# Gate stage of a quantized feed-forward: a kept tile moves ahead of a high part, weight work is split over tiles, unread products are spread out

### Which function is being tuned?

```python
def act_qdq(x):                                  # one scale for the whole tensor
    scale = jnp.maximum(jnp.max(jnp.abs(x)) / qmax, 1e-12)
    return jnp.clip(jnp.round(x / scale), -qmax - 1.0, qmax) * scale
...
x = act_qdq(x)
up = act_qdq(x @ lpbq_dequant(w_up).T)           # 768 x 256, 4-bit blocks of 32
gate = act_qdq(x @ lpbq_dequant(w_gate).T)
sig = fixed_qdq_u16(jax.nn.sigmoid(gate))
gate = act_qdq(gate * sig)
o = act_qdq(gate * up)
return o @ lpbq_dequant(w_down).T
```

### What was edited?

In the gate stage ScalarE keeps tile 2c before it makes the high part of chunk c + 3. VectorE's work on the up and down weights, done after tiles 0, 2, 4 and 6, is cut into eight parts: after tiles 0 and 1 the largest values of each, after 3 the scales, after 4 and 6 the integers, after 5 and 7 the values. The 24 unread matmuls after o tile 12 become eight after each of the o tiles 11 to 15 and eight more behind the last transpose before the down stage (`over_partitions(pe, "ao")`), 48 in all.

```diff
--- before.py
+++ after.py
@@ -1261,7 +1261,7 @@
         def pieces_before(c):
             return sum(len(pieces_of(i)) for i in range(c))
 
-        WARM = 24
+        WARM = 8
 
         def down_at(c, bb, t):
 
@@ -1320,34 +1320,28 @@
                                                    winv[:, group[0][4]:group[0][4] + 1], bank_dst(group, 0)[0],
                                                    ALU.mult, ALU.subtract).then_inc(S["ff_lo"], 1)
 
-                def up_and_down(c):
-
-                    if c == 0:
-                        ff_largest(dve, 1)
-                    elif c == 1:
-                        ff_largest(dve, 2)
-                    elif c == 2:
+                def up_and_down(t):
+
+                    if t < 2:
+                        ff_largest(dve, t + 1)
+                    elif t == 3:
                         power(dve, 6, 8, 4, 7, 256)
                         times(dve, "unit_u", "step_x", wscale[:, W_UP:W_UP + 1])
                         least(dve, "unit_u", "least_u")
-                        ff_integers(dve, 1)
-                        ff_values(dve, 1)
-                    elif c == 3:
-                        ff_integers(dve, 2)
-                        ff_values(dve, 2)
+                    elif t in (4, 6):
+                        ff_integers(dve, t // 2 - 1)
+                    elif t in (5, 7):
+                        ff_values(dve, t // 2 - 1)
 
                 integers(1)
                 integers(2)
-                for c in range(CH):
-                    if c + 3 < CH:
-                        integers(c + 3)
-                    largest_gate(2 * c)
-                    up_and_down(c)
-                    if 0 <= 2 * c - LATE_T < len(late):
-                        late_low(2 * c - LATE_T)
-                    largest_gate(2 * c + 1)
-                    if 0 <= 2 * c + 1 - LATE_T < len(late):
-                        late_low(2 * c + 1 - LATE_T)
+                for t in range(TL):
+                    if t % 2 == 0 and t // 2 + 3 < CH:
+                        integers(t // 2 + 3)
+                    largest_gate(t)
+                    up_and_down(t)
+                    if 0 <= t - LATE_T < len(late):
+                        late_low(t - LATE_T)
                 wait(dve, "ag_r", TL)
                 nc.vector.tensor_reduce(col["ag"], amax[:, 0], X, ALU.max).then_inc(S["ared"], 1)
                 gathered(dve, "ag")
@@ -1466,11 +1460,13 @@
                         over_partitions(pe, "ag")
                 over_partitions(pe, "au")
                 over_partitions(pe, "ap")
-                if WARM:
-                    o_done(pe, 12)
+                for n in (11, 12, 13, 14, 15):
+                    o_done(pe, n)
                     for i in range(WARM):
                         nc.tensor.matmul(ps[:, 0, 0:2 * C], wdT[:, 0, 0, 0:128], wdT[:, 0, 0:2], start=True, stop=True)
                 over_partitions(pe, "ao")
+                for i in range(WARM):
+                    nc.tensor.matmul(ps[:, 0, 0:2 * C], wdT[:, 0, 0, 0:128], wdT[:, 0, 0:2], start=True, stop=True)
 
                 def down(c, bb, t, m):
                     rows = slice(bb * N + t * TT, bb * N + (t + 1) * TT)
@@ -1530,10 +1526,10 @@
                 high(1)
                 high(2)
                 for c in range(CH):
-                    if c + 3 < CH:
-                        high(c + 3)
                     for t in (2 * c, 2 * c + 1):
                         keep(t)
+                        if t % 2 == 0 and c + 3 < CH:
+                            high(c + 3)
                         if LATE_T <= t < LATE_T + len(late):
                             late_high(t - LATE_T)
                 take(0)
```

### Where does the old version spend its time?

One profiled execution on the slowest core, in us unless ns is written; L12 is line 12 of the kernel. 1 busy time (PEld: TensorE's weight loads), 2 busy tenths in 40 slices (PEclk: granted clock), 3 DMA queues, 4 the chain that ended last, 5 costly groups with the idle time before them and its releaser, 6 DMA issues. The chain is left out here.

```text
span 781.7 us, 14720 instructions
## 1 busy us (share of the span) xinstructions
PE 622.6 (80%) x5193; PEld 459.4 (59%) x5193; DVE 602.3 (77%) x967; ACT 445.9 (57%) x636; POOL 161.5 (21%) x221
## 2 busy tenths in 40 slices
PE   4588899889989898998899876797999840035998
PEld 2457777767777677777677654343544310015997
DVE  6437887888788888878887888687569999797442
ACT  1436456546654664565466544434489993975762
POOL 4220222132113212220321100000023220770000
PEclk9689999999999999999999997799999995558999
DMA  7334223413440442144133310200024342600533
GB/s 188 116 48 49 29 34 63 63 18 43 61 47 14 60 61 33 27 61 61 20 42 56 55 56 14 81 1 0 1 120 189 129 162 88 239 0 1 159 118 96
DMA packets 39205, 52.82 MB, mean 68 GB/s; under 512 B 5724, under 2 KB 31772, under 8 KB 39164
## 3 DMA queue, kind: packets, MB, share of 16 engines
q1 hardware_dynamic: 38012, 51.49, 29.4%
q10 hardware_dynamic: 1152, 0.79, 0.5%
HBM read 22.74 MB, written 16.81 MB: 51 GB/s over the span
## 5 line engine op out<-in xcount | busy, mean ns | idle before, releaser
L803 DVE TENSOR_REDUCE mx<-ps 126x2 f32<-126x504 f32 (+1 forms) x192 | 125.7, 676 | 30.6 <-PE ps L651 29.3
L794 DVE TENSOR_TENSOR sbr<-ps,biasT 126x504 f32<-126x504 f32 x192 | 120.0, 676 | 23.8 <-PE ps L669 22.5
L879 ACT ACTIVATE pt<-sbr 126x504 f32<-126x504 f32 x192 | 110.8, 617 | 29.5 <-DVE sbr L794 23.8
L669 PE MATMUL ps<-q_st,k_st 66*126 66x252 f16 (+1 forms) x512 | 66.0, 254 | 21.0 <-DVE sbr L794 16.1
L648 PE MATMUL ps<-biasN,antib 126*126 126x504 bf16 x192 | 74.1, 386 | 3.4 <-DMA k_st<-kl 3.4
L651 PE MATMUL ps<-k_st,q_st 65*126 65x252 f16 (+1 forms) x512 | 73.7, 245 | 0.0
L1145 PE MATMUL ps<-x2t,wgT 128*128 128x504 f16 x288 | 66.1, 389 | 9.0 <-ACT gat L1511 5.7
L651 PEld LDWEIGHTS ps<-k_st,q_st 65*126 65x126 f16 x512 | 59.3, 137 | 16.9 <-issue 1.9
L669 PEld LDWEIGHTS ps<-q_st,k_st 66*126 66x126 f16 x512 | 49.2, 139 | 30.8 <-DVE sbr L794 20.9
L1145 PE MATMUL ps<-x2t,wuT 128*128 128x504 f16 x288 | 63.0, 376 | 5.1 <-ACT raws L1525 5.1
L1478 PE MATMUL ps<-wdT,raws 128*126 128x256 f16 x480 | 64.5, 277 | 2.8 <-DVE raws L1422 2.8
(11 more groups left out here) (199 smaller groups left out, 1406.2 us busy)
## 6 DMA issues: line engine op xcount, KB each, us to landing
up_raw<-raws SPq DMA_DIRECT2D x11, 756.0 KB, 3.2
x2t<-up_raw SPq DMA_DIRECT2D x6, 756.0 KB, 6.5
q_st<-qh SPq DMA_DIRECT2D x32, 128.0 KB, 3.7
k_st<-kh SPq DMA_DIRECT2D x32, 128.0 KB, 5.1
res<-hall SPq DMA_DIRECT2D x16, 252.0 KB
x2t<-res SPq DMA_DIRECT2D x16, 252.0 KB
out<-x2t SPq DMA_DIRECT2D x16, 252.0 KB
raws<-up_raw SPq DMA_DIRECT2D x5, 756.0 KB, 4.3
```

The lines of the kernel that those rows point to most:

```text
L669: last = nc.tensor.matmul(ps[0:TT, score_bank[name, part], n * w:(n + 1) * w], kS[par][0:P2_ROWS, hd, kt], qS[par][0:P2_ROWS, hd, N - w:N] ...
L794: nc.vector.tensor_tensor(sbr[0:TT, n % 4].rearrange("p (h w) -> p h w", w=w), ps[0:TT, score_bank[name, n], 0:2 * N].rearrange("p (h w) - ...
L803: nc.vector.tensor_reduce(mx[0:TT, 0 if w == TT else 1, heads[0]:heads[-1] + 1], ps[0:TT, score_bank[name, n], 0:2 * N].rearrange("p (h w) ...
L879: nc.scalar.activation(pt[0:TT, n // 3 % 2, n % 3], sbr[0:TT, n % 4], ACT.Exp).then_inc(S["exp_r"], 1)
```

### How fast was the old version?

| | |
|---|---|
| median of 3 runs | 789.38 us (789.22, 789.38, 1610.16) |
| the profiled execution's own time | 783.44 us |
| span of its trace | 781.7 us |
| mean granted TensorE clock in the span | 0.928 |

### Faster or slower?

Change in run time: -1.0%.

The changed kernel takes 781.18 us (median of 9 runs) against 789.38 us before (median of 9). The ratio of the two is 0.9897, with a 95% interval of 0.9868 to 0.9925: about 1% faster, within 2%. One run of each kernel was in a slow state (1610.16 and 3485.65 us) and is left out of the ratio.

A forecast was written before the change was run, and what follows sets the result against it. TensorE was taken to bound the gate stage; 6.7 us won there and 1.4 us at the down stage's opening sum to 8.1 us, so 789.4 becomes 781.3 us, range 777 to 787.

The forecast's parts named there:

- The main cause, order on ScalarE: Gate stage: a kept tile stands behind a later chunk's high part that waits for VectorE; TensorE waited 5.35 us together.
- The size in the gate stage: Gate stage: 6.7 us to be won, with 5.35 us of waits and 1.34 us of matmuls slowed after the longest wait.
- a few tenths of waiting before tile 11: Gate stage, followed through at the timeline's durations: only a few tenths of waiting are left before tile 11.
- Weights cut into eight parts: VectorE's weights' work in the gate stage: cut in eight, no high part waits as long; no separate size given.
- TensorE bounds the stage: Gate stage after the change: with only a few tenths of waiting left, TensorE sets its length.
- The clock at the down stage: Down stage opening: unread matmuls near 707 us should make the full clock hold, worth 1.4 us.
- strongest way to the other side: Gate stage wins nothing and the last eight hold the down stage back by 0.7 us: 790.1 us.
- VectorE's total work bounds the gate stage: First half of the way to 790.1 us: VectorE's total work sets the gate stage, so nothing is won there.
- the last eight run at half clock and hold the down stage back: Second half: clock fallen by 710 us, last eight at half speed take about 3.4 us, delaying the down stage 0.7 us.

### Why was the prediction right, and where it was not?

The change was predicted to take 781.3 us, in a range of 777 to 787; it took 781.18 us, with a ratio of 0.9897 (0.9868 to 0.9925). The main cause is the order on ScalarE, worth 5.61 us of the gate stage by itself.

The main cause, order on ScalarE: right. ScalarE works in program order. Before, it had to make the high part of a later chunk before it kept a tile that lay finished in PSUM, and that high part waited for VectorE, which was in the weights' work; TensorE then waited for the tile's banks. With that one order changed alone, and nothing else, the kernel took 782.26 us against 789.05, ratio 0.9902 (0.9875 to 0.9930), the same as the whole change within the intervals; the gate stage fell from 81.58 to 75.97 us and the waits of 0.96 and 3.80 us were gone. The Trainium skill's page "PSUM — Partial Sum Buffer", section "Engine vs sequencer instructions", says that ScalarE's queue is strictly first in, first out; the traces agree: in the kernel before ScalarE was idle for 7.93 us, made the high part at 530.07 us, and the two kept tiles behind it began only at 531.02 us, within 0.1 us of its end.

The size in the gate stage: right, a little high. Predicted were 6.7 us, 5.35 of waits and 1.34 of matmuls at half clock behind the longest wait; the stage became 6.08 us shorter. The waits fell from 5.66 to 0.68 us, and four tiles ran at full clock in 15.46 us. The hand count of a few tenths of waiting before tile 11 was right: 0.31 us before tile 9 and 0.37 us before tile 11. About 0.6 us was given back at the start of the stage, which TensorE entered at half clock in both traces and ran at it for 3.7 us before and 4.9 us after: its first 90 matmuls took 21.68 us; less 3.8 for the last 18, at full clock, the first 72 took 17.9 against 17.27 before. The matmuls themselves weren't changed. Together these make 5.7 of the 6.08 us. Most of the rest is that each stop costs a little beyond its wait: 18 matmuls with others right behind them take 3.82 us from start to start, and 3.99 us ahead of a stop, and four stops became two. One trace is no exact measure: in the six traces with the new order the stage took 74.64 to 75.97 us.

What the prediction left out: VectorE waited for the kept tiles as well, 3.2 us in the kernel before and not at all up to 545 us after. The chain of work ran through VectorE here both before and after, so this belongs to the gain. How the 6.08 us divide between this and TensorE's own waits is not shown; one moved line removed both.

Weights cut into eight parts: credited wrongly. The prediction said that "with the weights' work cut in eight no high part waits as long", and gave the gain to both edits together. Alone the cutting did nothing for the time (790.02 against 789.05 us, ratio 1.0009, 0.9980 to 1.0039), and in its trace the waits for kept tiles grew from 5.66 to 8.08 us. On top of the new order it took the remaining waits from 0.99 to 0.68 us, and in the other traces with the new order they are 0.68 to 0.70 us with it and 0.95 us without. The longest idle time of ScalarE ahead of a high part was 7.93 us before and 5.37 us after, but 5.50 us with the order alone and 7.16 us with the cutting alone: that too came from the order, since a tile is now kept in the midst of the idle time. Once the tile is kept first, what is left of it costs TensorE almost nothing.

"TensorE bounds the stage": half right. The chain of waits after runs through VectorE and the high parts it waits for from 508 to 543 us, and through TensorE from 545 us. Up to 543 us the two are nearly balanced, so that little waiting is left although VectorE leads.

The clock at the down stage: the number right, the mechanism wrong. The prediction was that the clock "should hold" from the unread matmuls near 707 us to the down stage, worth 1.4 us, since before the change it had lasted until 708 to 710 us after a stop near 705; the down stage became 1.43 us shorter, and its first matmul came 0.15 us later. The clock did not hold. TensorE stood idle for 3.1 us, less than the 4.4 us that the full clock had lasted in the trace before, yet it fell after about 2.8 us; the last eight unread matmuls began at half clock, and it rose while they ran. The price of a down stage that opens at full clock was right; that it did so in this trace is not shown to be more than luck. Without the last eight it fell and stayed down: the down stage opened at a mean clock of 0.63 and took 68.50 us against 66.86. With only the eight behind the last transpose, in two runs, the rise came 5.3 to 5.4 us after they began, inside the down stage, and from the largest value of o to the end it took 71.64 and 71.76 us, near the 71.74 before and over the 70.46 of the whole change. With 24 unread matmuls in their old place, after o tile 12, and the eight added, it was the same: 5.3 us and 71.60 us. So the 1.3 us seen in the one trace of the whole change can't be counted on. The ratio with the order alone and the ratio with the whole change differ by 0.0005, far inside their intervals; the unread matmuls' share is not shown by the times.

The prediction's strongest way to the other side, 790.1 us, had two halves. That VectorE's total work bounds the gate stage so that nothing is won was wrong by the 6.08 us: VectorE does lead most of the stage, but it had waits of its own to lose. That the last eight run at half clock and hold the down stage back did happen, by 0.15 us in place of 0.7, and by 0.45 us where they ran alone.

### What carries over to other kernels?

When an engine frees the buffers of a faster one and also does work for later, put the freeing first: here the work for later was three chunks ahead, while TensorE stood still for the full PSUM banks. Before cutting long work of a third engine into pieces, find the engine through which its delay reaches the critical one; undoing that link was worth 1%, and the cutting alone nothing. Unread matmuls ahead of a stage may open it at full clock, but in three of the four traces with eight of them directly ahead the clock rose too late, and that part of the kernel took 71.6 to 71.8 us against 71.7 to 72.0 without them.

### What did the runs show of the hardware?

The time that TensorE needs to be granted its full clock (2.4 GHz; half clock is 1.2) varies much at the same activity. After 36 to 38 us of idle time the first 24 unread matmuls, back to back, ran at half clock for 6.0 us with ScalarE's order changed alone, 5.7 us in the kernel before (696.9 to 702.6), 4.3 us in the whole change (694.2 to 698.6) and 2.8 us with the weights' work cut in eight alone (702.6 to 705.4). The fall varied too: 4.4 us after TensorE stopped in the kernel before, 2.8 us in the whole change. The Trainium skill's page "TensorE: Matmul & The Clock Gate", section "What's actually happening", says that the moment of the rise depends on where the first matmul lands and varies by 500 ns either way; the traces agree that it varies, but here by 3 us from the earliest to the latest. So one trace can't tell whether filling a gap of 3 us at the end of a stage pays.

The same instructions ahead of the gate stage took between 490.06 and 495.5 us in eight traces, more than the 2.3 us by which the profiled spans before and after differ. The cause was not pursued.
